# Edge scores of a graph attention layer: four encoding products issued as a group, relu on two tiles at once

## What was changed

The four encoding products of a quad are issued one behind the other at the quad's first tile, behind one wait. Two tiles share one bank of 512 columns, so that four banks hold two quads. ScalarE takes the relu of two tiles in one instruction, and the buffer of encodings has eight places for four. The lookups, the waits of each lookup, and VectorE's instructions stay, apart from the counts waited for and the place read.

```diff
@@ -1243,12 +1243,13 @@
         sb = lambda n, s, d=F32: stack.enter_context(nc.sbuf_tensor(g.tag + "s_" + n, s, d))
         rows = g.xn[:, :, :].rearrange("p t d -> p (t d)")[:, 0:RING * (HEADS + D)].rearrange("p (u d) -> p u d", u=RING)
         dst, onehot_t = sb("dst_across", [P, PARTS, Q * P], I32), sb("onehot_t", [P, 4, 2, P])
-        enc, mix, edge_attr = sb("enc", [P, 4, D]), sb("mix", [P, 4, D]), sb("edge_attr", [ENC, PARTS, Q * P], BF16)
+        enc, mix, edge_attr = sb("enc", [P, 2 * Q, D]), sb("mix", [P, 4, D]), sb("edge_attr", [ENC, PARTS, Q * P], BF16)
         ones_set = sem("ones_set")
         base_score = g.acct[:, 0, :].rearrange("p (t h) -> p t h", h=HEADS)
         by_place = ordered_scores(g).rearrange("p i (c h) -> p c i h", c=CH)
         block = stack.enter_context(nc.Block(g.tag + "edge_scores"))
         hflat = hs[:, :, :].rearrange("p t d -> p (t d)")
+        encs = lambda t: g.ps[t // 2 % 4][:, t % 2 * D:(t % 2 + 1) * D]
 
         @block.gpsimd
         def _(pool):
@@ -1295,11 +1296,12 @@
                 if t % REGS == 0:
                     nc.tensor.reg_load(window, g.window[0:1, t:t + REGS])
                 if t % Q == 0:
-                    pe.wait_ge(attrs[t // Q % PARTS], 64 * (t // U + 1))
-                if t >= 4:
-                    pe.wait_ge(relued, t - 3)
-                nc.tensor.matmul(g.ps[t % 4][:, 0:D], edge_attr[:, t // Q % PARTS, t % Q * P:(t % Q + 1) * P], w_rows[:, :],
-                                 start=True, stop=True).then_inc(encoded, 1)
+                    k = t // Q
+                    pe.wait_ge(attrs[k % PARTS], 64 * (t // U + 1))
+                    if k >= 2:
+                        pe.wait_ge(relued, 2 * (k - 1))
+                    for j in range(Q):
+                        nc.tensor.matmul(encs(t + j), edge_attr[:, k % PARTS, j * P:(j + 1) * P], w_rows[:, :], start=True, stop=True).then_inc(encoded, 1)
                 w = nc.tensor.snap(window[t % REGS], min_val=0, max_val=NT - 2)
                 pe.wait_ge(hot, t + 1)
                 if t >= 4:
@@ -1311,11 +1313,12 @@
 
         @block.scalar
         def _(act):
-            for t in range(ET):
-                act.wait_ge(encoded, t + 1)
-                if t >= 4:
-                    act.wait_ge(mixed, t - 3)
-                nc.scalar.activation(enc[:, t % 4, :], g.ps[t % 4][:, 0:D], ACT.Relu).then_inc(relued, 1)
+            for j in range(ET // 2):
+                t = 2 * j
+                act.wait_ge(encoded, t + 2)
+                if t >= 2 * Q:
+                    act.wait_ge(mixed, t - 2 * Q + 2)
+                nc.scalar.activation(enc[:, t % (2 * Q):t % (2 * Q) + 2, :], g.ps[j % 4][:, :].rearrange("p (k d) -> p k d", k=2), ACT.Relu).then_inc(relued, 1)
 
         @block.vector
         def _(dve):
@@ -1331,10 +1334,10 @@
 
             def use(t):
                 dve.wait_ge(looked, t + 1)
-                dve.wait_ge(relued, t + 1)
+                dve.wait_ge(relued, t // 2 + 1)
                 if t >= 4:
                     dve.wait_ge(reduced, t - 3)
-                nc.vector.tensor_tensor(mix[:, t % 4, :], g.ps[4 + t % 4][:, 0:D], enc[:, t % 4, :], ALU.mult).then_inc(mixed, 1)
+                nc.vector.tensor_tensor(mix[:, t % 4, :], g.ps[4 + t % 4][:, 0:D], enc[:, t % (2 * Q), :], ALU.mult).then_inc(mixed, 1)
                 dve.wait_ge(gathered[t % RING], 16 * (t // RING + 1))
                 nc.vector.tensor_tensor(base_score[:, t:t + 1, :], g.ps[4 + t % 4][:, D:D + HEADS].unsqueeze(1),
                                         rows[:, t % RING, 0:HEADS].unsqueeze(1), ALU.add).then_inc(based, 1)
```

## The program it belongs to

```python
def _L1_gnn_ref(x, W, a_src, a_dst, edge_W, edge_b, bias, edge_attr, edge_index):
    ...
    h = (x @ W.T).reshape(n, H, D)            # H = 8 heads, D = 32
    h_src = h[src]
    h_dst = h[dst]
    alpha = jnp.einsum('ehd,hd->eh', h_src, a_src) + jnp.einsum('ehd,hd->eh', h_dst, a_dst)
    enc = jax.nn.relu(edge_attr @ edge_W.T + edge_b).reshape(-1, H, D)
    alpha = alpha + jnp.sum(enc * h_dst, axis=-1)
    alpha = jnp.where(alpha >= 0, alpha, 0.2 * alpha)
    ...
```

## Baseline

| What | Before |
| --- | --- |
| time, median of three runs | 3396.81 us |
| profiled execution: its own time, its span | 3397.81 us, 3395.9 us |
| TensorE busy in the span | 2946.9 us (87%) |
| VectorE, ScalarE, GpSimd busy | 2001.1, 1181.9, 2051.2 us (59%, 35%, 60%) |
| encoding products, first and last start | 865.8 and 1414.7 us |
| from 1000 to 1100 us: TensorE, VectorE, ScalarE, GpSimd busy | 98.90, 89.46, 29.23, 74.22 us |
| the same stretch: granted TensorE clock, share of the DMA engines, bytes | 1.00, 0.93, 264 GB/s |
| slice of the page from about 1443 to 1528 us: TensorE busy, granted clock | 2 tenths, 5 tenths |

### Profiler output for the unedited kernel

The page is one execution under the profiler, slowest core; times in us unless marked ns, Lnnn a source line. Parts: engine busy times, 40 slices in busy tenths (PEclk is TensorE's granted clock), DMA queues, the critical chain, the costliest instruction groups (busy, mean ns, idle before and its releaser), DMA issues. The chain is left out here.

```text
span 3395.9 us, 49249 instructions
## 1 busy us (share of the span) xinstructions
PE 2946.9 (87%) x15157; PEld 2150.7 (63%) x15157; DVE 2001.1 (59%) x4783; ACT 1181.9 (35%) x2550; POOL 2051.2 (60%) x2082
## 2 busy tenths in 40 slices
PE   3888888898899999729996997999969969898898
PEld 2666666687555555419994664555749855446787
DVE  6766666894798989889996345200254445205432
ACT  4555553232222222449994221000133311103310
POOL 5777776766677777667665775577757732000064
PEclk9999999998899999859998998999969989998989
DMA  5555554101799988756764333755052254435363
GB/s 192 188 182 189 184 182 160 49 1 49 233 265 265 265 262 257 253 205 199 199 197 136 92 117 104 241 155 154 11 171 68 68 180 161 147 127 177 126 194 105
DMA packets 286321, 552.64 MB, mean 163 GB/s; under 512 B 63009, under 2 KB 181734, under 8 KB 285558
## 3 DMA queue, kind: packets, MB, share of 16 engines
q1 hardware_dynamic: 203238, 390.67, 34.6%
q0 software_dynamic: 82832, 158.84, 16.9%
HBM read 375.63 MB, written 174.69 MB: 162 GB/s over the span
## 5 line engine op out<-in xcount | busy, mean ns | idle before, releaser
L164 POOL DMA_INDIRECT edge_weights<-shares,share_cell x416 | 446.6, 1074 | 183.6 <-issue 77.7
L536 POOL DMA_INDIRECT layer_gnn_sum_rows<-xn_rows,src_cols x416 | 415.5, 999 | 154.8 <-issue 113.1
L1260 POOL DMA_INDIRECT xn_nodes<-gat_rows,src_cols x416 | 406.3, 977 | 148.8 <-issue 100.4
L155 POOL DMA_INDIRECT edge_counts<-repeats,count_cell x416 | 406.2, 976 | 144.3 <-issue 113.4
L1308 PE MATMUL bank<-layer_gnn_h_nodes,layer_gnn_s_onehot_t 128*128 x1664 | 485.2, 414 | 1.0 <-DVE layer_gnn_s_onehot_t L1329 0.2
L600 PE MATMUL bank<-layer_gnn_sum_onehot,layer_gnn_sum_rows 128*128 128x256 f32 x832 | 275.6, 414 | 81.4 <-DMA layer_gnn_sum_rows<-xn_rows,src_cols 71.8
L1308 PEld LDWEIGHTS bank<-layer_gnn_h_nodes,layer_gnn_s_onehot_t 128*128 128x128 f32 x1664 | 283.8, 190 | 80.0 <-issue 4.3
L1318 ACT ACTIVATE layer_gnn_s_enc<-bank 128x256 f32<-128x256 f32 x416 | 159.9, 384 | 401.4 <-PE bank L1301 399.6
L2963 PE MATMUL bank<-layer_gnn_b_weights,xn_nodes 128*128 128x391 f32 x768 | 255.1, 494 | 25.9 <-DMA layer_gnn_b_weights<-edge_weights 25.9
L1620 PE MATMUL bank<-layer_gnn_w_onehot,layer_gnn_w_part 128*128 128x256 f32 x832 | 250.7, 383 | 12.8 <-DVE layer_gnn_w_part L1665 11.6
L736 DVE TENSOR_TENSOR edge_sums_turned<-edge_sums_turned,bank 128x512 f32 x208 | 142.9, 687 | 159.1 <-PE bank L601 156.6
(11 more groups left out here) (647 smaller groups left out, 5998.8 us busy)
## 6 DMA issues: line engine op xcount, KB each, us to landing
kept_rows<-xn_nodes SPq DMA_DIRECT2D x104, 512.0 KB, 4.1
layer_gnn_w_rows<-kept_rows SPq DMA_DIRECT2D x104, 512.0 KB, 4.4
edge_weights<-layer_gnn_sum_zeros SPq DMA_DIRECT2D x108, 400.0 KB
layer_gnn_b_weights<-edge_weights SPq DMA_DIRECT2D x54, 782.0 KB, 4.5
layer_gnn_gcn_sum_counts<-edge_counts SPq DMA_DIRECT2D x50, 836.0 KB, 4.3
layer_gnn_s_dst_across<-in_dst_row SPq DMA_DIRECT2D x104, 256.0 KB
edge_counts<-layer_gnn_no_edges SPq DMA_DIRECT2D x25, 836.0 KB, 8.5
layer_ffn_e_w<-in_l1f_w SPq DMA_DIRECT2D x16, 1024.0 KB, 7.5
```

What stands on the lines that cost most here:

```text
L155: nc.gpsimd.indirect_dma_start(g.counts, bass.IndirectOffsetOnAxis(ap=g.cell[:, sent(t):sent(t) + 1].bitcast(U32), axis=0), g.repeats[:, s ...
L164: nc.gpsimd.indirect_dma_start(g.weights, bass.IndirectOffsetOnAxis(ap=g.share_cell[:, sent(t):sent(t) + 1].bitcast(U32), axis=0), g.share ...
L536: nc.gpsimd.indirect_dma_start(rows[:, t % U, :], None, table, bass.IndirectOffsetOnAxis(ap=g.srcc[:, t:t + 1].bitcast(U32), axis=0)).then ...
L1260: nc.gpsimd.indirect_dma_start(rows[:, t % RING, :], None, htable, bass.IndirectOffsetOnAxis(ap=g.srcc[:, t:t + 1].bitcast(U32), axis=0)). ...
```

## A guess before measuring

The prediction took TensorE to bound the stage at 1.30 us a tile, then gathers at 1.25: 21 us, less longer gathers and stalls, left 18 us off 3397 us, so 3379 us, between 3366 and 3392 us.

## Measured

Run time went down by 0.64%.

The changed kernel takes 3375.31 us (median of four runs, 3371.74 to 3378.87), the kernel before 3397.8 us in the same comparison. The ratio is 0.9936, with a 95% interval of 0.9924 to 0.9949: some 22 us faster. The profiled execution took 3371.74 us, with a span of 3369.7 us.

The account below looks back on a forecast made before the run.

Parts of the forecast that it names:

- TensorE bounded the stage: Edge-score stage: TensorE repeats each tile's pattern every 1.30 us without a gap, 0.21 us encoding product and 1.09 us lookups.
- the gathers would become the limit: GpSimd's gathers in this stage: 0.95 + 0.30 us, 1.25 us a tile, where TensorE could go at 1.22 us.
- The size of the gain, 18 us: Whole stage: 416 x (1.30 - 1.25) = 21 us, a little less for longer gathers and stalls, so 18 us left.
- TensorE would save 32 us: Encoding products on TensorE: four behind one wait save 0.31 us a quad, times 104 quads, 32 us.
- a weight load stands open behind a wait: Encoding product on TensorE: 0.10 us of its 0.21 us is the weight load standing open after a wait.
- left the lookups at 1.09 us: Lookup passes on TensorE: they keep their own waits and registers, so their 1.09 us a tile stays.
- VectorE would let the stage shrink by at most 60.9 us: VectorE's multiply: its 60.9 us of idle time before it was taken as the most the stage could shrink.
- the relu in pairs is off the path: ScalarE's relu: pairs halve its instructions, off the path; a quad's first tile waits longer, but beneath its own lookup.
- The way to a slower kernel: VectorE waits for just-landed gathers, TensorE's clock halves over a tenth of the stage: some 52 us, 3431 us; chance of slower 0.05.

## Review

### Why the prediction was right

The main cause: issued four together, the encoding products no longer alternate with the one-hot lookups tile by tile, which freed TensorE, the limit until then (4.30 for 5.20 us a quad), and the stage of the edge scores shortened until GpSimd's gathers, 531.3 us from first to last without a stop, set its length. The kernel went from 3397.8 to 3375.3 us, where 3379 us had been forecast within 3366 to 3392 us.

**That TensorE bounded the stage was right.** With a quarter of the gathers left out of the kernel before, GpSimd stood still for 163 us and the kernel took 3399.75 us, the same (ratio 1.0001).

**That the gathers would become the limit was right.** With the same gathers left out of the changed kernel it took 3338.9 us and the stage 488.0 us, not 525.1. In the changed kernel without the stores of the gathered rows the DMA engines' share fell from 0.91 to 0.63 and the stage stayed at 526.2 us, so the limit is GpSimd's issue. The Trainium skill has this as one way to be DMA-bound ("Perfetto Trace Analysis", What "DMA-bound" means): where the issuing engine's track is solid with DMA slices, that time is the making of descriptors, not the moving of data. The run without stores agrees as to the moving of data (share 0.63, 526.2 us); what GpSimd does within the 0.95 us of a gather, no run shows.

**The size of the gain, 18 us for 22 measured, was luck in part: two errors cancelled.** The forecast took 416 x (1.30 - 1.25) = 21 us from the pace of the gathers and left 18 us, allowing 3 us for longer gathers and stalls. The 1.25 us was the common gather with its gap (median 0.946 us and 0.30); with the longer ones in between, the unbroken row takes 531.3/415 = 1.28 us a tile, and it shrank by 542.1 - 531.3 = 10.8 us only. The other half was not in the sum at all. Before, GpSimd ran up to 12 tiles ahead, and 14.9 us went by from its last gather to the last base score; now that it is the limit the lead is gone and the tail is 3.3 us, a gain of 11.6 us. Together 22.4 us, which is the stage's 547.5 - 525.1.

**That TensorE would save 32 us was too small by a factor of three, and its reason was wrong.** The forecast held that a weight load stands open behind a wait, so that four products behind one wait hide three loads of 0.10 us, and left the lookups at 1.09 us. The products did so: three more cost 0.54 - 0.21 = 0.33 us, 0.11 each, as estimated. But three lookups in four now follow another lookup and take 0.89 us, though each still has its waits and its registers. With the products alternating again and every second one without a wait, all took 0.21 us and all lookups 1.09 us. So the load stands open at the change from one kind of product to the other, both ways: 0.10 us into the product, 0.20 us into the lookup. That is as long as one weight load of either kind lasts in the trace of the kernel before (medians 0.090 and 0.190 us). The potential is 94 us, not 32; it changed nothing in the forecast time because the gathers cut off either.

**That VectorE would let the stage shrink by at most 60.9 us was not a bound.** The forecast took VectorE's idle time before the multiply for all that it could give. Where VectorE has work waiting in the changed kernel, its multiplies start 1.07 us apart, as its timeline shows (1382.45 to 1389.91 us, seven tiles):

```profile
1382.45 0.42 DVE L1340 TENSOR_TENSOR layer_gnn_s_mix<-bank,layer_gnn_s_enc 128x256 f32<-128x256 f32 x1
...
1389.91 0.43 DVE L1340 TENSOR_TENSOR layer_gnn_s_mix<-bank,layer_gnn_s_enc 128x256 f32<-128x256 f32 x1
```

At 1.07 us a tile for 1.30, VectorE could give 416 x 0.23 = 96 us (an estimate). With a quarter of the gathers left out of both kernels the stage fell by 58 us, from 546.4 to 488.0 us, and VectorE still waited 34.1 us for lookups. The slip cost the forecast nothing, because the gathers stopped the stage earlier.

**That the relu in pairs is off the path held beside the grouped products:** with one relu for each tile the changed kernel took 3374.8 us. It did not hold in general: paired relu without the grouping made the kernel 14 us slower than before.

**The way to a slower kernel** was that VectorE waits for gathers just landed and TensorE's granted clock falls. Both came, but small. VectorE waits 35.4 us in all for gathers, and the mean granted clock over the stage fell from 0.99 to 0.96 (1.00 is 2.4 GHz, 0.5 is 1.2 GHz): behind a stop of 1.48 us, with a granted clock of 0.69, sixteen passes took 5.51 us in place of 3.83. It costs nothing here, as TensorE has slack behind the gathers: without the stores of the gathered rows the granted clock was 0.99 and the stage no shorter, 526.2 us.

### What to carry to other kernels

Work out where the next limit stands before counting what the present one saves: here 94 us of TensorE time were freed and 22 us were to be had, because gathers that seemed to be waiting needed 531 us in a row, where the stage before took 547. When the limit passes to an engine that ran ahead, its lead is a gain of its own, once (11.6 us here), beside the change of pace. Here small products between large ones of another kind cost more than their own time (0.30 us for each change there and back); group them, and if results are then taken in pairs, make sure that both halves come out together.

### What the hardware showed beyond that

The weight loads of four lookups in a row run beneath the passes. From the changed kernel with a quarter of the gathers left out, the timeline of one quad, weight loads and lookup passes:

```profile
1151.33 3.41 PEld L1312 LDWEIGHTS bank<-layer_gnn_h_nodes,layer_gnn_s_onehot_t 128*128 128x128 f32 x16 [0.21 <-issue]
1151.33 3.83 PE L1312 MATMUL bank<-layer_gnn_h_nodes,layer_gnn_s_onehot_t 128*128 x16
```

Sixteen loads run within 3.41 us of the 3.83 us in which sixteen passes run, so nearly all of them lie beneath a pass. All use the full 128 rows. The Trainium skill ("TensorE: Matmul & The Clock Gate", The mechanism) has, in its list of what overlaps, that a load overlaps running products only where its row group differs; the same section also names a background weight buffer as a target that lets a load go ahead. This trace shows the overlap with the same rows, so the rule of the list does not hold here, and the measurement decides. Whether the load left open at a change comes from the data type (bfloat16 and float32) or from the rows (30 and 128), no run here separates.

With those gathers out of the way TensorE and VectorE run side by side: a quad takes 4.29 us (1150.79 to 1155.08), 1.07 us a tile, and VectorE's multiplies start 1.06 us apart. The next stops are TensorE's own: it stood idle there for 23.6 us in 12 places ahead of a quad's products, one for every 32 tiles, which is how often its registers are loaded anew. The loading itself was not tried apart.
